# TensorE's products of constants left out of a token-routed attention and expert kernel

## The chip, the cores and the metric

The kernel runs on one core of a Trainium2 chip. The metric is the device time of one execution in microseconds (us). Before the change it is 237.27 us, the median of three runs (237.05 to 241.19).

## The reference, cut to what matters

1024 tokens of 256 values pass through two stages, each with a residual sum. The first picks one of four small experts by the token's id, with the context tensor as all three of its weights. The second is a mixture of eight experts, two for each token, and one shared expert.

```python
# stage 1: ctx = ctx_2048 (4, 256, 256); the expert of a token comes from its id
h = layernorm(x)
expert_ids = minimum(clip(token_ids, 0, 12499) // 3125, 3)
for e in range(4):
    y = (silu(h @ ctx[e].T) * (h @ ctx[e].T)) @ ctx[e].T
    out = where(expert_ids == e, y, out)
x = x + out
# stage 2
h = layernorm(x)
w, idx = top_k(softmax(h @ gate_w), 2); w = w / w.sum()
for e in range(8):
    out2 += comb[:, e] * ((silu(h @ gate[e]) * (h @ up[e])) @ down[e])
x = x + out2 + shared_expert(h)
```

## The kernel before

The five engines have programs of their own, written out by hand and tied together with semaphores. Every float32 product is made of three products of a high and a low part (`product`, L1131), so each weight chunk has to be split in a high and a low part first. ScalarE (ACT) makes high parts (L522); GpSimd (POOL) makes low parts (`low_part`, L439) and for some chunks the high ones too (`high_part`, L428); VectorE (DVE) makes the low parts of activations and of the first two chunks (`low`, L706).

1. *Ordering stage* (0 to about 17 us). DVE counts the tokens of each of the four experts, and TensorE turns the counts into positions: three small products (L1148 to L1150), then eight with a one-hot matrix that give each row's number (L1158, awaits `o_put` and `o_hot`). POOL then gathers the rows in their new order (`fetch`, L407), with a power on POOL between them (L416). TensorE transposes the context weights (L1168, 16 transposes, awaits the load of the context) and, when DVE has `put_st` ready, moves the layernorm's statistics to the new order with 16 products of the float32 one-hot matrix (L1173, awaits `o_put_st`). DVE makes scale and shift of them (L809, L811).
2. *First expert stage* (to about 55 us), six pairs of tiles, `PAIRS`, in the written order of each engine: normalize (ACT for even pairs, L564; DVE for odd ones, `norm1`, L828), `x_turn`, `up`, `a_turn`, `down`. On DVE the order is `x_low(0)`, `norm1(1)`, `chunk_low(0)`, `gated(0)`, `x_low(1)`, `chunk_low(1)`, `norm1(3)` (two instructions of L828), `a_low(0)`, and so on: `a_low(0)` releases the second part of `down(0)` on TensorE. On POOL the eight gathers of rows are followed by `high_part` and `low_part` of chunks 2 to 7, and between the chunks by `root2(q)` (L445), which waits for DVE's second statistics.
3. *Shared expert and routing* (to about 94 us): six tiles of the shared expert, the gate, the choice of two experts, and scatters of the rows to memory (L453).
4. *Routed tiles* (from about 94 us): 23 tiles, each loaded by SP (`load_x`, L332) after the tile before has been turned (`fx_turn`), multiplied on TensorE, and stored. SP issues in one order: `load_x(0)`, chunk 12, `load_x(1)`, chunk 13, and so on; a chunk's load waits for POOL's low part of the chunk that held its buffer. The high part of chunks 12 and later is made by ACT behind the first routed tiles, POOL's low part follows it, and POOL goes on with chunks 18 to 26.

`warm(n)` (L1141) makes n products of the constant `ones` with itself (128x128 by 128x512 bf16) into `ps_xT`, which nobody reads. It is called ahead of the offsets (5), ahead of the row numbers (6), behind them (12), behind the transposes of the context (5), behind the statistics (5) and between the last shared tile's `f_down(5)` and the first routed tile's `fx_turn(LEAD)` (6): 39 products.

Of the kernel before, what the change touches and what calls it, by code (L numbers as in the profile page):

```python
# [15 lines left out]
P = 128  # L16
# [4 lines left out]
def xattn_moe_ffn(nc, x, token_ids, ctx_w, gate_w, base_gate_up, base_down, expert_gate_up, expert_down, out):  # L21
# [53 lines left out]
    with ExitStack() as ctx:  # L75
        def sb(name, shape, dt=F32):
            return ctx.enter_context(nc.sbuf_tensor(name, shape, dt))

        def psum(name, cols):
            return ctx.enter_context(nc.psum_tensor(name, [P, cols], F32))  # L80
# [27 lines left out]
        ones = sb("ones", [P, P], BF16)  # L108
# [96 lines left out]
        ps_xT = psum("ps_xT", HALF)  # L205
# [308 lines left out]
        def _(act):  # L514
# [79 lines left out]
            def norm_high(q):  # L594
                act.wait_ge(r_xT, q)
                (hi, _), c = x2_cols(mains[q][-1] if q == 4 else mains[q][0])
                n = len(mains[q]) * D
                high(hi[:, c:c + n], ps_x2[:, 0:n], r_xh)
# [518 lines left out]
        def _(pe):  # L1117
            m = nc.tensor.matmul
# [16 lines left out]
            def cols(pair, at):  # L1135
                return [t[:, at:at + P] for t in pair]

            def warm(n):

                for _ in range(n):  # L1140
                    m(ps_xT[:, :], ones[:, :], ones[:, :].unsqueeze(1).to_broadcast([P, 4, P]), start=True, stop=True)  # L1141

            pe.wait_ge(k_ones, 1)
            warm(5)

            pe.wait_ge(k_sort, 3)
            pe.wait_ge(o_cum, 1)
# [2 lines left out]
            m(begins_ps, ones[:, :], upto_e[:, :], start=True, stop=True).then_inc(o_off, 1)  # L1150

            warm(6)
            pe.wait_ge(o_put, 1)
            for i in range(NT):
                if i % (NT // 2) == 0:
                    pe.wait_ge(o_hot, 1 + i // (NT // 2))
                last = m(row_ps, hot_b[:, i, :], put_no[:, i, :, :], start=i == 0, stop=i == NT - 1)  # L1158
            last.then_inc(o_no, 1)
            warm(12)  # L1160

            pe.wait_ge(k_id, 2)
            pe.wait_ge(ld_ctx, 16)
            for k in range(KC):
# [2 lines left out]
                    c = r if k == 0 else r % 4  # L1167
                    last = nc.tensor.transpose(bank[:, c * P:(c + 1) * P], ctx_raw[:, r, k * P:(k + 1) * P], ident[:, :])  # L1168
                last.then_inc(c_T, 1)
            warm(5)  # L1170
            pe.wait_ge(o_put_st, 1)
            for i in range(NT):
                last = m(stat_ps, hot_p[:, i, :], put_st[:, i, :, :], start=i == 0, stop=i == NT - 1)  # L1173
            last.then_inc(o_st, 1)
            warm(5)

            def x_turn(q):
                for s, i in enumerate(PAIRS[q]):
# [80 lines left out]
            def fx_turn(t):  # L1259
                n = moved_tile(t)  # L1260
                if isinstance(t, int) and t >= T_R1:
                    src = xa[:, LEAD + t - T_R1, :]
                else:
                    pe.wait_ge(f_in, (n + 1) * 16)
                    src = x_in
                turn(ps_xT, src, KC).then_inc(f_xT, 1)
# [18 lines left out]
            def f_down(t, col, *free):  # L1285
                pe.wait_ge(f_ah, t + 1)
                pe.wait_ge(*free)
                at = lambda k: col + (KC * GU + k * D)
                product(ps_dn[:, 0:D], lambda k: cols((aT_hi, aT_lo), k * P),
                        lambda k: (w_hi[:, ds(at(k), D)], w_lo[:, ds(at(k), D)]), FC, f_al, t + 1).then_inc(f_dn, 1)  # L1290
# [68 lines left out]
            f_down(4, 0, f_add, 4)  # L1359
            f_turn(5)  # L1360
            f_down(5, 0, f_add, 5)
            warm(6)
            fx_turn(LEAD)

            pe.wait_ge(t_ready, 1)
# [68 lines left out]
```

## Time and profile before

| | |
|---|---|
| median of 3 runs | 237.27 us (237.05 to 241.19) |
| the profiled execution | 237.01 us, of which its span is 235.0 us |
| TensorE (PE) busy | 203.9 us, 87% of the span |
| TensorE's weight loads (PEld) busy | 172.5 us, 73% |
| GpSimd (POOL) busy | 161.0 us, 69% |
| VectorE (DVE) busy | 115.8 us, 49% |
| ScalarE (ACT) busy | 96.5 us, 41% |
| mean granted TensorE clock | 0.954 of full speed |
| HBM traffic over the span | 132 GB/s |

All times inside an execution count from the start of its span. A granted clock of 1.00 is 2.4 GHz and one of 0.50 is 1.2 GHz. PE is TensorE's products, PEld its weight loads, SP the engine that issues most of the DMAs. "x5" means five instructions in one row, and an entry in square brackets is the time that the engine sat idle before them and what it waited for. Ends of products are modelled, so rows that follow each other overlap a little; distances are taken from start to start. A busy share says little here, since the stages have different limits: the chain of work that ended last tells which engine set the time where.

### The profile page before, as it was taken

The page shows a single profiled execution, that of the slowest core. Times are in us where ns is not written, and L with a number is a line of the kernel's source. Part 1 is how long each engine was busy: PE and PEld are TensorE (multiplying, and loading weights), DVE is VectorE, ACT ScalarE, POOL GpSimd, SP SyncE. Part 2 cuts the span into 40 slices and gives each one's busy share as a digit, 9 for nine tenths or more (in the row PEclk, how much of TensorE's full clock was granted, in tenths as well). Part 3 has the DMA queues.
Part 4 walks back from the last instruction along what each step waited for, and adds up shares of the span by engine and source line. Part 5 has one row for each costly group of instructions (what it writes and reads, how often), then busy time and mean ns, then how long its engine had stood idle before and what let it go on. Part 6 is the DMA issues. An engine that isn't in the chain of part 4 may idle for free.

```text
span 235.0 us, 4680 instructions
## 1 busy us (share of the span) xinstructions
PE 203.9 (87%) x1252; PEld 172.5 (73%) x1253; DVE 115.8 (49%) x311; ACT 96.5 (41%) x187; POOL 161.0 (69%) x135
## 2 busy tenths in 40 slices
PE   6985599999779996799999999999989999999330
PEld 1454498798669884587889988898878898889230
DVE  3955947867946657232334333342332442428810
ACT  2774335454523453236753344334334334343100
POOL 5387990899975763928988998999970275734530
PEclk9999979999967999999999999999999999999955
DMA  5983627022241371554766344341221154431210
GB/s 183 362 284 101 237 89 244 8 89 92 89 156 68 114 265 49 197 206 137 230 183 211 135 155 148 142 134 51 61 67 42 48 156 124 144 112 63 73 67 0
DMA packets 19515, 31.22 MB, mean 133 GB/s; under 512 B 2640, under 2 KB 14672, under 8 KB 19504
## 3 DMA queue, kind: packets, MB, share of 16 engines
q1 hardware_dynamic: 14624, 18.62, 24.3%
q0 software_dynamic: 3744, 11.41, 14.9%
q10 hardware_dynamic: 1136, 1.06, 1.5%
q8 instruction: 6, 0.10, 0.2%
q14 instruction: 5, 0.04, 0.1%
HBM read 22.82 MB, written 8.26 MB: 132 GB/s over the span
## 4 chain that ended last, share of the span: by engine, by line
PE 38%; POOL 31%; DVE 14%; issue 6%; ACT 3%; DMA 3%; ACTq 1%; DVEq 1%; POOLq 1%; SPq 0%
PE ps_up L1131 19%; POOL w_lo L439 14%; POOL w_hi L428 11%; PE ps_dn L1131 11%; PE ps_at L1122 3%; POOL raw L470 2%; DVE xres L1068 2%; DMA io<-rows_in 1%; DVE xa L828 1%; PE ps_xT L1122 1%; POOL io L407 1%; DMA ids<-in_itok_BxS_dram 1%; DVE aT_lo L706 1%; DVE pick L900 1%; PE ps_rt L1235 1%
## 5 line engine op out<-in xcount | busy, mean ns | idle before, releaser
L439 POOL TENSOR_TENSOR w_lo<-raw,w_hi 128x1024 fp32r<-128x1024 f32 x25 | 59.6, 2390 | 11.6 <-ACT w_hi L522 5.7
L706 DVE TENSOR_TENSOR aT_lo<-ps_at,aT_hi 128x512 fp32r<-128x512 f32 (+1 forms) x37 | 25.2, 682 | 48.0 <-ACT aT_hi L522 48.0
L1131 PE MATMUL ps_up<-w_lo,xT_hi 128*128 (+2 forms) x126 | 39.9, 398 | 3.4 <-ACT xT_hi L522 1.5
L931 DVE TENSOR_TENSOR hid<-hid,ps_up 128x512 f32<-128x512 f32 x31 | 21.3, 687 | 36.8 <-PE ps_up L1131 36.7
L1131 PE MATMUL ps_up<-w_hi,xT_lo 128*128 (+2 forms) x126 | 36.8, 373 | 0.5 <-DVE xT_lo L706 0.5
L1131 PE MATMUL ps_up<-w_hi,xT_hi 128*128 (+2 forms) x126 | 36.7, 373 | 0.0
L428 POOL TENSOR_TENSOR w_hi<-raw,zeros 128x1024 fp32r<-128x1024 f32 x15 | 35.9, 2396 | 0.8 <-issue 0.7
L1131 PE MATMUL ps_dn<-w_hi,aT_lo 128*128 (+1 forms) x146 | 26.2, 298 | 6.7 <-DVE aT_lo L706 6.7
L1131 PE MATMUL ps_dn<-w_lo,aT_hi 128*128 (+1 forms) x146 | 27.6, 307 | 1.4 <-ACT aT_hi L522 1.4
L606 ACT ACTIVATE hid<-ps_up 128x512 f32<-128x512 f32 x31 | 18.6, 598 | 23.5 <-PE ps_up L1131 23.5
L502 POOL DMA_INDIRECT raw<-rows_done,slots x16 | 15.3, 956 | 17.9 <-issue 16.0
L1131 PEld LDWEIGHTS ps_dn<-w_hi,aT_lo 128*128 128x128 f32 x146 | 21.7, 202 | 7.5 <-DVE aT_lo L706 7.5
L1131 PEld LDWEIGHTS ps_up<-w_lo,xT_hi 128*128 128x128 f32 x126 | 21.3, 191 | 7.3 <-issue 4.9
L1131 PEld LDWEIGHTS ps_up<-w_hi,xT_lo 128*128 128x128 f32 x126 | 22.9, 188 | 4.9 <-DVE xT_lo L706 0.7
L522 ACT ACTIVATE aT_hi<-ps_at 128x512 fp32r<-128x512 f32 (+1 forms) x37 | 21.9, 592 | 11.1 <-PE ps_at L1122 8.3
L1131 PEld LDWEIGHTS ps_up<-w_hi,xT_hi 128*128 128x128 f32 x126 | 22.9, 188 | 4.4
L1131 PE MATMUL ps_dn<-w_hi,aT_hi 128*128 (+1 forms) x146 | 25.6, 293 | 0.0
L1122 PE MATMUL ps_at<-ident,hid 128*128 128x128 f32 x146 | 22.7, 278 | 2.7 <-DVE hid L931 1.7
L522 ACT ACTIVATE xT_hi<-ps_xT 128x256 fp32r<-128x256 f32 (+1 forms) x31 | 12.9, 418 | 27.0 <-PE ps_xT L1122 27.0
L1131 PEld LDWEIGHTS ps_dn<-w_lo,aT_hi 128*128 128x128 f32 x146 | 21.2, 195 | 2.8 <-ACT aT_hi L522 2.1
L1131 PEld LDWEIGHTS ps_dn<-w_hi,aT_hi 128*128 128x128 f32 x146 | 21.8, 203 | 0.0
L453 POOL DMA_INDIRECT rows_in<-xa,slots x16 | 15.6, 972 | 6.2 <-issue 4.0
(212 smaller groups left out, 282.6 us busy)
## 6 DMA issues: line engine op xcount, KB each, us to landing
raw<-_ffn_expert_gate_up_dram SPq DMA_DIRECT2D x10, 512.0 KB, 3.4
raw<-_ffn_expert_gate_up_dram POOLq DMA_DIRECT2D x6, 512.0 KB, 3.7
io<-rows_in SPq DMA_DIRECT2D x23, 128.0 KB, 2.1
rows_done<-io SPq DMA_DIRECT2D x23, 128.0 KB
raw<-n_L_ffn_expert_down_dram SPq DMA_DIRECT2D x5, 512.0 KB, 3.4
raw<-n_L_ffn_expert_down_dram POOLq DMA_DIRECT2D x3, 512.0 KB, 3.9
raw<-in_ctx_dram SPq DMA_DIRECT2D x1, 1024.0 KB, 8.3
raw<-_L_ffn_base_gate_up_dram SPq DMA_DIRECT2D x2, 512.0 KB, 9.4
```

What stands on the lines that cost most here:

```text
L428: g.tensor_tensor(w_hi[:, w:w + CH].rearrange("p (f d) -> p f d", d=D), raw[:, (h % RAW) * CH:(h % RAW + 1) * CH].rearrange("p (f d) -> p ...
L439: g.tensor_tensor(w_lo[:, w:w + CH], raw[:, (h % RAW) * CH:(h % RAW + 1) * CH], w_hi[:, w:w + CH], ALU.subtract).then_inc(w_los, 1)
L453: g.indirect_dma_start(out=xs[:, :], in_=xa[:, i, :], in_offset=None, out_offset=bass.IndirectOffsetOnAxis(ap=slots[:, i, k:k + 1].bitcast ...
L470: g.dma_start(raw_slot(h), chunk_src(h)).then_inc(ld_late[h % RAW], 16)
L502: g.indirect_dma_start(out=got[:, TOPK * i + k, :], out_offset=None, in_=ys[0:RT_TILES * P, :], in_offset=bass.IndirectOffsetOnAxis(ap=slo ...
L522: a.activation(out, src, ACT.Copy).then_inc(done, 1)
L606: a.activation(hid[:, 0:I], ps_up[:, 0:I], ACT.Silu).then_inc(f_silu, 1)
L706: v.tensor_tensor(out, src, hi, ALU.subtract).then_inc(done, 1)
L931: v.tensor_tensor(hid[:, 0:I], hid[:, 0:I], ps_up[:, I:GU], ALU.mult).then_inc(f_act, 1)
L1068: v.scalar_tensor_tensor(out=xres[:, i, :], in0=got[:, TOPK * i + k, :], scalar=share[:, k, i:i + 1], in1=xres[:, i, :], op0=ALU.mult, op1 ...
L1122: last = nc.tensor.transpose(dst[:, k * P:(k + 1) * P], src[:, k * P:(k + 1) * P], ident[:, :])
L1131: last = m(dst, lhs(k)[a], rhs(k)[b], start=(n == 0 and k == 0), stop=(n == len(parts) - 1 and k == ks - 1))
```

## The change

The helper `warm` and its six calls are left out. No other instruction, wait or buffer changes.

```diff
-            def warm(n):
-
-                for _ in range(n):
-                    m(ps_xT[:, :], ones[:, :], ones[:, :].unsqueeze(1).to_broadcast([P, 4, P]), start=True, stop=True)
-
             pe.wait_ge(k_ones, 1)
-            warm(5)
 
             pe.wait_ge(k_sort, 3)
             pe.wait_ge(o_cum, 1)
...
-            warm(6)
             pe.wait_ge(o_put, 1)
...
             last.then_inc(o_no, 1)
-            warm(12)
 
             pe.wait_ge(k_id, 2)
             pe.wait_ge(ld_ctx, 16)
...
                 last.then_inc(c_T, 1)
-            warm(5)
             pe.wait_ge(o_put_st, 1)
             for i in range(NT):
                 last = m(stat_ps, hot_p[:, i, :], put_st[:, i, :, :], start=i == 0, stop=i == NT - 1)
             last.then_inc(o_st, 1)
-            warm(5)
...
             f_down(5, 0, f_add, 5)
-            warm(6)
             fx_turn(LEAD)
```

## Rows read from the trace of the kernel before

**Rows 1.** The page: the chain that ended last, by line

```profile
PE ps_up L1131 19%; POOL w_lo L439 14%; POOL w_hi L428 11%; PE ps_dn L1131 11%; PE ps_at L1122 3%; POOL raw L470 2%; DVE xres L1068 2%; DMA io<-rows_in 1%; DVE xa L828 1%; PE ps_xT L1122 1%; POOL io L407 1%; DMA ids<-in_itok_BxS_dram 1%; DVE aT_lo L706 1%; DVE pick L900 1%; PE ps_rt L1235 1%
```

**Rows 2.** The same chain in order of time (start, length, what), 12 to 28

```profile
12.44 1.71 POOL stat L416
...
20.42 1.48 PE ps_up L1131 x10
...
24.97 3.38 DVE xa L828 x2
```

**Rows 3.** The same chain, 93 to 96

```profile
93.77 1.31 PE ps_xT L1141 x6
```

**Rows 4.** The timeline of the ordering stage (start, length, engine, line, instruction)

```profile
4.62 2.72 PE L1141 MATMUL ps_xT<-ones 128*128 128x512 bf16 x6
...
10.81 1.04 PE L1168 MATMUL ps_up<-ident,raw 128*128 128x128 f32 x8
...
12.55 1.24 PE L1141 MATMUL ps_xT<-ones 128*128 128x512 bf16 x5
...
14.64 1.96 PE L1173 MATMUL ps_dn<-hid,xres 128*128 128x22 f32 x16 [0.85 <-DVE hid L803]
...
17.05 1.09 ACT L564 ACTIVATE io<-io,shift,scale 128x256 f32<-128x256 f32 x2 [1.11 <-DVE shift L811]
```

**Rows 5.** PE by stretches: busy, instructions, granted clock, DMA share, GB/s

```profile
0.00:4.00 4.00, 2.31 (x5) 1.00 0.39 101
...
28.00:32.00 4.00, 3.00 (x14) 0.63 0.11 25
32.00:36.00 4.00, 4.00 (x34) 0.94 0.30 115
```

**Rows 6.** The timeline of PE where it waits, and at both clocks

```profile
29.00 0.80 PE L1131 MATMUL ps_dn<-w_hi,aT_lo 128*128 128x256 f32 x2 [2.29 <-DVE aT_lo L706]
...
30.03 0.63 PE L1131 MATMUL ps_dn<-w_lo,aT_hi 128*128 128x256 f32 x2
30.45 0.63 PE L1131 MATMUL ps_dn<-w_hi,aT_lo 128*128 128x256 f32 x2
...
34.88 0.40 PE L1131 MATMUL ps_dn<-w_lo,aT_hi 128*128 x2
35.12 0.40 PE L1131 MATMUL ps_dn<-w_hi,aT_lo 128*128 x2
...
89.90 0.66 PE L1122 MATMUL ps_at<-ident,hid 128*128 128x128 f32 x4 [1.04 <-DVE hid L931]
```

**Rows 7.** The timelines of DVE and POOL, 23 to 60

```profile
23.76 1.22 DVE L706 TENSOR_TENSOR w_lo<-raw,w_hi 128x1024 fp32r<-128x1024 f32 x1
...
25.21 3.14 DVE L828 TENSOR_SCALAR xa<-xres,scale,shift 128x256 f32<-128x256 f32 x1
...
25.82 2.37 POOL L428 TENSOR_TENSOR w_hi<-raw,zeros 128x1024 fp32r<-128x1024 f32 x1
28.27 2.37 POOL L439 TENSOR_TENSOR w_lo<-raw,w_hi 128x1024 fp32r<-128x1024 f32 x1
...
28.27 0.68 DVE L706 TENSOR_TENSOR aT_lo<-ps_at,aT_hi 128x512 fp32r<-128x512 f32 x1
...
41.95 0.57 POOL L445 TENSOR_TENSOR rstd<-veps,neg_half 128x1 f32<-128x1 f32 x1 [6.45 <-DVE veps L876]
...
56.70 2.38 POOL L439 TENSOR_TENSOR w_lo<-raw,w_hi 128x1024 fp32r<-128x1024 f32 x1
...
58.12 1.02 DVE L902 TENSOR_TENSOR hot_e<-iota,pick 128x48 f32<-128x48 f32 x1
...
64.83 0.19 DVE L902 TENSOR_TENSOR hot_e<-iota,pick 128x32 f32<-128x32 f32 x1
```

**Rows 8.** The timeline of SP ahead of the first routed tiles

```profile
94.44 0.34 SPq L308 DMA_DIRECT2D raw<-_ffn_expert_gate_up_dram  x1
...
96.02 0.34 SPq L332 DMA_DIRECT2D io<-rows_in  x1
```

## The prediction

> **What bounds the kernel now.** I read the page first, then the chain that ended last in order of time, then the timelines of the places where that chain touches the changed lines, and last the granted clock by stretches. The page's shares say that TensorE is busy 87% of the span, but the chain is shared [rows 1]: TensorE's `up` and `down` products hold 30% of it, POOL's splits of weights 25%. So a change on TensorE counts only in those stretches in which the chain runs through it. In the ordering stage it runs through POOL's gathers and its power, and touches TensorE at the 16 statistics products and then at `up(0)` [rows 2, 4]. It then sits on DVE in `norm1(3)` for 3.38 us [rows 2], returns to TensorE, and reaches POOL at 41.95, where POOL has waited 6.45 us for DVE's statistics [rows 7]: whatever delay arrives there goes on into the rest. Later it passes straight through the last six of the removed products, 1.31 us at 93.77 [rows 3]. So of the six calls one lies on the chain and five lie beside it.
>
> **The five calls of the ordering stage: their own time.** They cost nothing now. The reader is to see waits behind them: after the fourth call (12.55 to 13.79) TensorE still waits 0.85 us for DVE before the statistics [rows 4]; the fifth ends about when ACT's first normalized tile arrives, which the first `x_turn` needs anyway [rows 4]. The twelve ahead of the transposes may hold those back by a few tenths, but ACT and DVE come to the transposed weights through other waits, and the chain goes by POOL's power, which ends at 14.15 (12.44 + 1.71) [rows 2]. I take 0 for all five; the bounds are 0 and a gain of 0.3.
>
 Without them the stage offers TensorE only short pieces of work, and I take the lower level from the start until well behind `up(0)`. What that costs: the same kind of pair of 256-column products is 0.42 us apart at the lower level (30.03 to 30.45) and 0.24 at the upper (34.88 to 35.12) [rows 6], a factor of 1.75. The 16 statistics products take 1.96 us [rows 4]; by that factor 3.4, so +1.5 (bounds 0, if they are limited by something other than the clock, and +2.0, doubled). The part of `up(0)` on the chain is ten products, 1.48 us [rows 2], five pairs at 0.18 more each: +0.9 (bounds 0 and +1.5). The 16 transposes get longer too, but eight of them take 1.04 now [rows 4], so all 16 at twice that end about 4.2 us after 10.81, at 15.0 in the worst case against a statistics start at 14.64; I take 0, bound +0.4. DVE thus comes to the middle of the stage 2.4 us later, bounds 0 and 3.9.
>
> The Trainium skill (TensorE: Matmul & The Clock Gate, "What's actually happening") says that the throttled state is the default and that activity releases it. The distances in [rows 4] agree; by that rule the change gives up what the products were buying, which is the +2.4 above.
>
> **Where the 2.4 us arrive.** They meet a stall. In the trace the second instruction of `norm1(3)` starts at 25.21 and takes 3.14 us; it ends at 28.35, while POOL's split, from 25.82 for 2.37 us, ends at 28.19 [rows 7]. It looks like an instruction of DVE that is held until POOL's is done. A second place shows it: L902 takes 1.02 us from 58.12 and ends at 59.14, POOL's split from 56.70 ends at 59.08, and the same line takes 0.19 elsewhere [rows 7]. So part of the delay could be slept off in that stall. But the stall is one of a row of them: POOL's gathers depend on the row numbers, not on TensorE's statistics until late, so POOL's splits stay at 25.82 and 28.27 while DVE comes later. `chunk_low(1)`, now at 23.76, would start at 26.2, inside the first split, and it has two inputs from the same memory, like L902. My working: it is held to 28.19, takes its 1.22 us, to 29.4; POOL's next split then runs 2.37 us, to 31.8; `norm1(3)` gets through there, and `a_low(0)`, now at 28.27, starts at 31.9, +3.6. Against it stands the clock: before, TensorE's 2.29 us of waiting are followed by 3.4 us at 1.2 GHz ((1 - 0.63) x 2 x 4 = 3.0 in the stretch to 32, and (1 - 0.94) x 2 x 4 = 0.5 in the next) [rows 5, 6], which cost 1.7. After the change TensorE, running slower, is at work in much of that time, and may have come up to the upper level when `a_low(0)` arrives: -1.7, bounds -1.7 and 0. The stage's sum is +1.9, bounds -1.7 (all of the delay slept off and the clock up) and +3.6 for this case.
>
> The Trainium skill (SBUF — State Buffer, "Who interferes with whom") says that VectorE and GpSimd share one pair of ports under an exclusive lock held for the whole instruction, and that a VectorE instruction with two inputs in SBUF contends too. The two stalled rows agree; by it `chunk_low(1)` would indeed be held, and each further instruction of `norm1` would be open to another wait, which is the second rival below.
>
> **The six products ahead of the first routed tile.** They are 1.31 us of the chain [rows 3], and the turn behind them has its rows in time (its load was issued long before). That is the ceiling of the gain. SP takes some back: the load of chunk 12 goes out at 94.44 when POOL frees its buffer, whatever TensorE does, and the second tile's row load stands behind it, at 96.02 [rows 8]; it can't move up by the full 1.31. What hides the rest is that the second tile's turn has other work ahead of it on TensorE. I take a gain of 1.0; bounds 0 and 1.31. Does TensorE slow down there? The granted clock fell after a wait of 2.29 us [rows 5, 6]; before these products the row with a wait has 1.04 [rows 6], and without them the next is about as long as ACT's copy. I take no fall.
>
> **The sum**, against the profiled execution's 237.01 us (235.0 of span and 2.0 around it, 0.26 below the median of 237.27): 237.0 + 1.9 - 1.0 = 237.9 us.
>
> **The rivals.**
> 1. *Everything is slept off*: `norm1(3)` and `a_low(0)` end with the same split of POOL as before, or TensorE comes up to speed without the products. For it speaks the 2.9 us of stall (3.14 less the 0.24 by which the first of the two holds up the second, 24.97 to 25.21 [rows 2, 7]), more than the 2.4 of delay; against it that three instructions must now pass at one gap of POOL's. Then 237.0 - 1.0 = 236.0, and 234.3 where the 1.7 of the clock is won too.
> 2. *A slower kernel by one more hold*: the two instructions of `norm1(3)` are let through at two different gaps of POOL's. POOL has splits of two chunks there, four in a row, so another 2.4 us can be lost; TensorE then waits over 3 us, longer than the wait after which the clock fell [rows 6], and the 1.7 are not won back. 237.9 + 2.4 + 1.7 = 242.0, 2.0% above the median. It decides from the point where `chunk_low(1)` comes after POOL's first split has begun, a delay of 2.1 us (25.82 - 23.76). Against it: DVE's second instruction can already stand ready when the first leaves.
> 3. *The clock falls ahead of the routed tiles*: three shorter waits in a row could do what one long one did. Each 3.4 us at the lower level costs 1.7: 239.6, and 241.3 if it lasts twice that. Against it: a wait of 1.04 there brought no fall with the products still to come.
>
> **How the numbers follow.** The forecast has 0.45, the first rival 0.23, the second 0.25, the third 0.07. About 2% is what a measurement of this kernel can tell from no change: 232.5 and 242.0. Half of the second rival's cases and a fifth of the third's end above that, 0.14 in all with what else may go wrong; below 232.5 I leave 0.02; between them 0.84. The range, 235.3 to 241.6, leaves out the best of the first rival and the upper half of the second, about 2 in 10. The likeliest case's own range is 236.0 (its stage at +0.2 with a gain of 1.2) to 239.6 (+3.6 - 1.0).
>
> **What would show it.** The L1173 products at 3 us or more, ending near 18; the granted clock or the distances of pairs at 0.42 in `up(0)`; `chunk_low(1)` longer than 1.22 and ending with a split of POOL's; `a_low(0)` at 30.9 to 32 (near 28.3 is the first rival, past 33 the second); POOL's power at L445 at 42 to 45; and then, at the first routed tile, a lead 1.0 smaller than the lag there. The forecast is wrong if TensorE runs at the upper level in the ordering stage without the products, if POOL's splits move with DVE, or if the last turn has to wait for its rows.

## The result, and the profile of the kernel after

The kernel after takes 241.41 us (median of six, 239.64 to 242.32), beside 238.44 us for the kernel before in the same comparison (median of six, 236.72 to 242.00): a ratio of 1.015, interval 1.008 to 1.022. The forecast was 237.9 us in a range of 235.3 to 241.6, so the time lies at the very edge of the range, 3.5 us above the value named. The executions of the kernel before fall into two groups (237.27, 237.05 and 236.72; 239.61, 241.19 and 242.00), and those of the kernel after lie all with the upper one. The ratio sets them against the four shorter ones of the kernel before. That there are two groups turns out to be the heart of the case.

| | before | after |
|---|---|---|
| the profiled execution | 237.01 us, span 235.0 | 242.08 us, span 239.9 |
| PE busy | 203.9 us, 87% | 198.9 us, 83% |
| POOL busy | 161.0 us, 69% | 160.3 us, 67% |
| DVE busy | 115.8 us, 49% | 118.6 us, 49% |
| mean granted TensorE clock | 0.954 | 0.928 |

The page of the kernel after, the chain that ended last by line (beside [rows 1]):

```profile
PE ps_up L1131 34%; PE ps_dn L1131 19%; PE ps_at L1122 5%; PE ps_xT L1122 3%; POOL w_lo L439 3%; POOL w_hi L428 2%; DVE xa L828 2%; DVE xres L1068 2%; DMA io<-rows_in 2%; POOL io L407 1%; DMA ids<-in_itok_BxS_dram 1%; DVE w_lo L706 1%; DVE aT_lo L706 1%; DVE pick L900 1%; DVE hid L931 1%
```

TensorE's `up` and `down` now hold 53% of the chain instead of 30%, POOL's splits 5% instead of 25%. POOL has had to wait for the first stage, and the chain passes by TensorE.

The timeline of PE in the ordering stage of the kernel after (start, length, engine, line, instruction, idle time before it). Here L1160 is the transposes of the context (L1168 before) and L1164 the statistics (L1173 before); the lines ahead of 1135 are those of the kernel before.

```profile
10.23 1.94 PE L1160 MATMUL ps_up<-ident,raw 128*128 128x128 f32 x8 [1.95 <-DMA raw<-in_ctx_dram]
...
14.84 1.96 PE L1164 MATMUL ps_dn<-hid,xres 128*128 128x22 f32 x16 [0.96 <-DVE hid L803]
17.91 1.18 PE L1122 MATMUL ps_xT<-ident,io 128*128 128x128 f32 x4 [1.10 <-ACT io L564]
19.86 0.77 PE L1131 MATMUL ps_up<-w_lo,xT_hi 128*128 128x256 f32 x2 [0.78 <-ACT xT_hi L522]
...
21.64 0.63 PE L1131 MATMUL ps_up<-w_lo,xT_hi 128*128 128x256 f32 x2
22.07 0.63 PE L1131 MATMUL ps_up<-w_hi,xT_lo 128*128 128x256 f32 x2
```

The transposes run at 1.2 GHz (eight in 1.94 us instead of 1.04). The statistics take 1.96 us as in [rows 4], and `up(0)` has pairs 0.43 apart, the lower level of [rows 6]. PE by stretches (busy, instructions, granted clock, DMA share, GB/s; beside [rows 5]):

```profile
16.00:20.00 4.00, 2.12 (x13) 0.68 0.88 324
20.00:24.00 4.00, 3.98 (x16) 0.50 0.48 132
24.00:28.00 4.00, 3.13 (x22) 0.97 0.46 167
28.00:32.00 4.00, 0.04 (x1) 0.89 0.60 175
32.00:36.00 4.00, 2.59 (x12) 0.50 0.22 87
```

From 28 to 32 us TensorE does nothing. The timelines of DVE and POOL show what it waits for (beside [rows 7]), first DVE's:

```profile
23.79 0.69 DVE L838 TENSOR_TENSOR hid<-hid,ps_up 128x512 f32<-128x512 f32 x1 [1.45 <-ACT hid L574]
...
25.25 2.81 DVE L706 TENSOR_TENSOR w_lo<-raw,w_hi 128x1024 fp32r<-128x1024 f32 x1
27.99 4.77 DVE L828 TENSOR_SCALAR xa<-xres,scale,shift 128x256 f32<-128x256 f32 x2
32.68 0.68 DVE L706 TENSOR_TENSOR aT_lo<-ps_at,aT_hi 128x512 fp32r<-128x512 f32 x1
```

and POOL's, same execution:

```profile
21.03 1.00 POOL L407 DMA_INDIRECT xres<-in_x_dram,row_no  x1 [0.30 <-issue]
...
24.56 2.41 POOL L428 TENSOR_TENSOR w_hi<-raw,zeros 128x1024 fp32r<-128x1024 f32 x1
27.05 3.21 POOL L439 TENSOR_TENSOR w_lo<-raw,w_hi 128x1024 fp32r<-128x1024 f32 x1
30.22 2.39 POOL L428 TENSOR_TENSOR w_hi<-raw,zeros 128x1024 fp32r<-128x1024 f32 x1
...
46.80 0.57 POOL L445 TENSOR_TENSOR rstd<-veps,neg_half 128x1 f32<-128x1 f32 x1 [11.75 <-DVE veps L876]
```

`chunk_low(1)` comes inside POOL's first split, is held and takes 2.81 us instead of 1.22. Both instructions of `norm1(3)` are then held, 4.77 us for the two (2.43 for the first alone), where before the first passed and only the second waited. `a_low(0)` comes at 32.68, 4.41 us later than in [rows 7], and POOL reaches its power at 46.80 instead of 41.95. The span grows by as much (239.9 - 235.0 = 4.9), but not in one piece: ahead of the first routed tile the lag is down to 3.61 us (96.16 beside 92.55 for the same `down`), and the first routed `up` brings it back to 4.92. Two things ahead of the first hold are not of the kind that was forecast: POOL's first split starts at 24.56, 1.26 us *earlier* than before, and the sixth gather behind its power takes 1.00 us, where the same gather took 2.15 in the kernel before.

At the place of the last six products, ahead of the first routed tile, PE's timeline of the kernel after reads (beside [rows 3] and [rows 6]):

```profile
93.50 0.66 PE L1122 MATMUL ps_at<-ident,hid 128*128 128x128 f32 x4 [1.03 <-DVE hid L931]
94.84 0.74 PE L1131 MATMUL ps_dn<-w_lo,aT_hi 128*128 128x256 f32 x4 [0.69 <-ACT aT_hi L522]
96.16 1.22 PE L1131 MATMUL ps_dn<-w_hi,aT_lo 128*128 128x256 f32 x4 [0.57 <-DVE aT_lo L706]
...
99.41 1.22 PE L1131 MATMUL ps_up<-w_lo,xT_hi 128*128 x2 [0.75 <-ACT xT_hi L522]
```

The clock falls after three short waits (1.03, 0.69 and 0.57 us), ahead of the place where the six products stood, and the first routed `up` runs at 1.2 GHz.

### The profile page after: what moved, and what is told of

It is laid out like the page before. It is cut to its first block, busy times and chain, and to the rows that moved or that the text cites. A ratio compares the mean times of both kernels' runs of the same rounds, so it can differ in the third digit from the quotient of the medians.

```text
span 239.9 us, 4602 instructions
## 1 busy us (share of the span) xinstructions
PE 198.9 (83%) x1213; PEld 173.2 (72%) x1214; DVE 118.6 (49%) x311; ACT 96.6 (40%) x187; POOL 160.3 (67%) x135
## 4 chain that ended last, share of the span: by engine, by line
PE 64%; DVE 14%; POOL 8%; ACT 3%; issue 3%; DMA 3%; ACTq 1%; SPq 0%; DVEq 0%; POOLq 0%
PE ps_up L1131 34%; PE ps_dn L1131 19%; PE ps_at L1122 5%; PE ps_xT L1122 3%; POOL w_lo L439 3%; POOL w_hi L428 2%; DVE xa L828 2%; DVE xres L1068 2%; DMA io<-rows_in 2%; POOL io L407 1%; DMA ids<-in_itok_BxS_dram 1%; DVE w_lo L706 1%; DVE aT_lo L706 1%; DVE pick L900 1%; DVE hid L931 1%
## 5 line engine op out<-in xcount | busy, mean ns | idle before, releaser
L439 POOL TENSOR_TENSOR w_lo<-raw,w_hi 128x1024 fp32r<-128x1024 f32 x25 | 60.4, 2420 | 13.2 <-ACT w_hi L522 7.2
L1131 PE MATMUL ps_up<-w_lo,xT_hi 128*128 (+2 forms) x126 | 41.4, 412 | 2.3 <-ACT xT_hi L522 1.5
L1131 PE MATMUL ps_up<-w_hi,xT_lo 128*128 (+2 forms) x126 | 38.1, 385 | 0.0
L1131 PE MATMUL ps_up<-w_hi,xT_hi 128*128 (+2 forms) x126 | 37.9, 383 | 0.0
L1131 PEld LDWEIGHTS ps_up<-w_hi,xT_lo 128*128 128x128 f32 x126 | 24.0, 198 | 4.8 <-DVE xT_lo L706 0.3
L1131 PEld LDWEIGHTS ps_up<-w_hi,xT_hi 128*128 128x128 f32 x126 | 23.9, 197 | 4.4
L1131 PEld LDWEIGHTS ps_up<-w_lo,xT_hi 128*128 128x128 f32 x126 | 22.4, 202 | 6.5 <-issue 3.9
L616 ACT ACTIVATE io<-ps_dn 128x256 f32<-128x256 f32 x23 | 8.8, 383 | 26.3 <-PE ps_dn L1131 26.3
```

The costliest lines, as they stand in the source:

```text
L439: g.tensor_tensor(w_lo[:, w:w + CH], raw[:, (h % RAW) * CH:(h % RAW + 1) * CH], w_hi[:, w:w + CH], ALU.subtract).then_inc(w_los, 1)
L616: a.activation(y_out, ps_dn[:, 0:D], ACT.Copy).then_inc(f_y, 1)
L1131: last = m(dst, lhs(k)[a], rhs(k)[b], start=(n == 0 and k == 0), stop=(n == len(parts) - 1 and k == ks - 1))
```

## The experiments

Below, "two holds" means that both instructions of `norm1(3)` are held by POOL's splits, as after, and "one hold" that only the second is, as in the profile before. POOL's power at L445 comes at 41.95 to 43.18 with one and at 46.61 to 47.87 with two. Each group of runs shares a chip and runs of the kernel before on it.

**Which of the calls carries the loss?** The last call alone, and the five of the ordering stage alone, were left out of the kernel before.

```diff
             f_down(5, 0, f_add, 5)
-            warm(6)
             fx_turn(LEAD)
```

> The kernel before with only the six products ahead of the first routed tile left out. Theory A (the granted clock falls in the three short waits of the last shared tile once these products are gone, as in the changed kernel, where it read 0.50 from 95.97 on): the first routed tile's twelve products take 4 to 4.6 us instead of 3.03, and the time is 0.3 to 1.5 us above before. Theory B (the products only cost their own 1.31 us there, and the fall in the changed kernel came from its shifted times): the granted clock stays at 1.00 and the time is 1.0 to 1.3 us below before.

```diff
             pe.wait_ge(k_ones, 1)
-            warm(5)
...
-            warm(6)
             pe.wait_ge(o_put, 1)
...
             last.then_inc(o_no, 1)
-            warm(12)
...
                 last.then_inc(c_T, 1)
-            warm(5)
...
             last.then_inc(o_st, 1)
-            warm(5)
```

> The kernel before with only the five calls of the ordering stage left out. Theory A (the delay comes from VectorE's instructions held by GpSimd's splits, once up(0) runs at 1.2 GHz): chunk_low(1) takes 2.8 us instead of 1.22, the two instructions of norm1(3) take 2.4 us each, a_low(0) starts near 32.7, GpSimd's power at L445 near 46.8 instead of 41.95, and the time is 3 to 5 us above before. Theory B (most of the changed kernel's loss lies at the routed tiles): below 1.5 us above before.

Measured: 241.55 us (239.14 to 242.16), ratio 0.9995 (0.997 to 1.002), without the last call; 241.98 us (240.63 to 243.53), ratio 1.001 (0.998 to 1.005), without the ordering calls. Neither loses anything, since the kernel before itself takes 241.71 us on this chip (23 executions, 240.04 to 244.24). Both profiles have two holds, even e1's, which keeps every ordering product: `a_low(0)` at 32.47 and 32.83. So the first theories had their rows right (e1's twelve routed products take 4.64 us at the lower clock, e2 has both holds) and the time wrong, since the kernel before is mostly on the course of two holds too. One term of the forecast does show in e2, the statistics at 1.2 GHz:

```profile
14.71 3.61 PE L1169 MATMUL ps_dn<-hid,xres 128*128 128x22 f32 x16 [0.86 <-DVE hid L803]
```

The 1.65 us by which it is longer bring DVE later into the same holds, and cost nothing in the end.

**What if the holds are taken away?** POOL's splits of its first chunks were made to wait until all five instructions of `norm1` are done, the two of `norm1(3)` and the single one of `norm1(5)` behind them included, in the kernel after (e3) and in the kernel before (e4).

```diff
             made_high = [0]
...
+            pool.wait_ge(a_xn_dve, 5)
             for n, h in enumerate(POOL_CH):
                 pool.wait_ge(ld_raw[h], 16)
```

> The changed kernel with one wait more: GpSimd begins its splits of chunks 2 to 7 only when all five instructions of VectorE's norm1 are done. Theory A (holds): the instructions of norm1 take 0.4 us each and chunk_low(1) 1.22, a_low(0) starts near 27 to 28, and the time falls 3 to 5 us below the changed kernel, to about that of before or below. Theory B (the loss is TensorE's slower clock itself, holds or not): no more than 1.5 us below the changed kernel.

> The kernel before with the same wait on GpSimd. Theory A: norm1(3) no longer takes 3.38 us, a_low(0) starts near 25.5, TensorE's wait of 2.29 us and the fall of its clock at 29 go away, GpSimd's power at L445 comes 2.5 to 4 us sooner, near 38 to 39.5, and the time is 2 to 4 us below before. Theory B (GpSimd's later splits take the gain back, since its two chunks now end near 37 to 38 behind the power's turn): within 1 us of before.

Measured on the chip of e1 and e2: 235.91 us (234.54 to 240.70), ratio 0.975 (0.971 to 0.979), with the products left out, and 234.78 us (232.97 to 239.60), ratio 0.970 (0.965 to 0.974), with them. In e3 `norm1(3)` passes at once, on DVE's timeline

```profile
25.07 1.22 DVE L707 TENSOR_TENSOR w_lo<-raw,w_hi 128x1024 fp32r<-128x1024 f32 x1
26.20 0.73 DVE L829 TENSOR_SCALAR xa<-xres,scale,shift 128x256 f32<-128x256 f32 x2
26.85 0.69 DVE L707 TENSOR_TENSOR aT_lo<-ps_at,aT_hi 128x512 fp32r<-128x512 f32 x1
```

and POOL, which starts its splits only at 29.55, is still at its power earlier than in the first profile, at 41.55 beside 41.95. In e4 the power comes at 42.72, not at the 38 to 39.5 that was expected. The wait is worth 6.9 us in the kernel before (241.71 - 234.78). Beside the profile of the unchanged kernel with two holds (f1 below, on another chip) e4 is 4.0 us ahead at POOL's power (42.72 beside 46.69) and 5.6 over the span (234.1 beside 239.7); what gives the rest behind the power was not followed up. Without holds the removed products are worth about 1 us (235.91 - 234.78), in intervals that overlap.

**Is it the change at all?** Both kernels unchanged, on another chip, beside eleven further executions of the kernel before (241.21 us, 236.50 to 243.85).

> The kernel before, unchanged, beside the others of this call on one chip. Theory A (the kernel before has two courses, by whether TensorE's clock is still at the upper level through up(0)): its profile shows either the first course (a_low(0) near 28.3, 235 to 237 us) or that of the changed kernel (chunk_low(1) and norm1(3) held, a_low(0) near 32.5, 240 to 242 us), and nothing between. Theory B (the kernel before always takes the first course, and slower times have other causes): a_low(0) near 28.3 whatever the time.

> The changed kernel, unchanged, beside the others of this call. Theory A: always the held course, a_low(0) at 32.5 to 33, 240 to 242.5 us, so that its distance from before is 4 us where before takes its first course and near nothing where before takes the held one. Theory B: 2.5 to 3.5 us above before in any case.

Measured: the kernel before 241.51 us (236.63 to 243.26), the kernel after 241.87 us (240.21 to 243.21). The two are the same within their spread. The profile of the kernel *before* now has two holds; POOL's timeline

```profile
20.82 1.00 POOL L407 DMA_INDIRECT xres<-in_x_dram,row_no  x1 [0.30 <-issue]
...
24.37 2.38 POOL L428 TENSOR_TENSOR w_hi<-raw,zeros 128x1024 fp32r<-128x1024 f32 x1
...
46.69 0.57 POOL L445 TENSOR_TENSOR rstd<-veps,neg_half 128x1 f32<-128x1 f32 x1 [11.85 <-DVE veps L876]
```

and DVE's

```profile
20.90 1.22 DVE L706 TENSOR_TENSOR w_lo<-raw,w_hi 128x1024 fp32r<-128x1024 f32 x1
...
25.03 2.82 DVE L706 TENSOR_TENSOR w_lo<-raw,w_hi 128x1024 fp32r<-128x1024 f32 x1
27.77 4.78 DVE L828 TENSOR_SCALAR xa<-xres,scale,shift 128x256 f32<-128x256 f32 x2
```

have the lengths of the rows of the kernel after to 0.03 us and stand 0.1 to 0.2 us ahead of them; f2's rows, of the kernel after on the same chip, start within 0.02 us of them up to `norm1(3)`. Over all comparisons 6 of the 57 executions of the kernel before lie under 238 us, three of them in the first comparison; of the twelve of the kernel after none does, too few to tell whether the change moves the odds.

**Is it the clock in `up(0)`?** In f1 and in the kernel after `up(0)` ran at 1.2 GHz, in the first profile at 2.4. So the kernel before was given further products that keep the clock up there.

```diff
             x_turn(0)
+            warm(4, ps_x2)
             pe.wait_ge(c_los, 2 * KC)
             pe.wait_ge(o_tabs, 2)
             up(0)
...
                     if n == 1:
+                        if low_ready == (a_xl, 1) and not held_done:
+                            held_done.append(1)
+                            warm(3, ps_x2)
                         pe.wait_ge(*low_ready)
```

> The kernel before with seven products more, in TensorE's two waits ahead of and inside up(0) (four and three, into a bank that nobody reads then), so that it has no wait longer than a few tenths from the statistics to the end of up(0). Theory A (the clock at up(0) decides over the holds): the pairs of up(0) stay 0.24 us apart, a_low(0) starts near 28.3, and the time is 236 to 237.5 us whatever the unchanged kernel does beside it. Theory B (the holds come by themselves): the held course as often as in the unchanged kernel.

Measured: 241.08 us (240.21 to 242.06). The clock holds, `gated(0)` on DVE comes at 22.83 instead of f1's 23.57, and nothing is won. `chunk_low(1)` is ready at 24.03, while POOL is in its last gather (from 23.70), and is held until the first split, from 24.68, is done:

```profile
24.03 4.13 DVE L706 TENSOR_TENSOR w_lo<-raw,w_hi 128x1024 fp32r<-128x1024 f32 x1
28.08 4.77 DVE L828 TENSOR_SCALAR xa<-xres,scale,shift 128x256 f32<-128x256 f32 x2
```

The theory that the clock decides over the holds falls. What stands beside the number of holds in every profile so far in which POOL's order is untouched is the sixth gather: 2.15 us and a split at 25.82 in the first profile with one hold, 1.00 and splits at 24.37 to 24.68 in e1, f1, f2, f3 and after. It starts 0.08 to 0.10 us ahead of DVE's `chunk_low(0)` in all of these; in e2, where `chunk_low(0)` comes 1.7 us behind it, it takes 0.96, with two holds. As only one of these profiles has the long gather, this was put to the test.

**Forcing the course.** The sixth gather was made to wait until `chunk_low(0)` is done, which costs POOL about what the hold did: in the kernel before (g1), in the kernel after (g2) and in e1's kernel (g3). On this chip the kernel before takes 242.16 us (eleven executions, 240.89 to 244.09).

```diff
             for i in items[3:]:
...
+                if i == items[8]:
+                    pool.wait_ge(w_los_dve, 1)
                 fetch(i)
```

> The kernel before, products and all; POOL's sixth of the eight row gathers after the power waits until DVE's chunk_low(0) is done, so that it cannot slip in ahead of it. Theory (two courses, picked at the sixth gather): the gather starts near 22.2, POOL's first split near 25.8 as in the first profile instead of 24.4, chunk_low(1) takes its 1.2 us ahead of it, one instruction of norm1(3) is held and not two; all executions lie with the lower group of the kernel before, 236.5 to 237.7, ratio near 0.98. Rival (the course is set elsewhere, say by the clock or the chip): the times stay spread over 236.5 to 244 like before's, ratio 1.00.

> The same wait in the kernel after, so that both kernels can be compared in one course. Theory: the removed products cost something of their own beside the course: chunk_low(1) comes near 25 because up(0) runs at 1.2 GHz, ends near 26.3 and pushes POOL's split back by about half a us; with the lower clock at the routed tiles the time is 1 to 1.5 us above the kernel before with this wait, 238 to 239. Rival A (all of the change's cost was the course): equal to the kernel before with this wait within 0.5 us. Rival B (the delay of up(0) brings the second hold back by itself): a_low(0) near 32.5 again and 240 to 242.

> The kernel before with the wait of the sixth gather and without the six products ahead of the first routed tile alone. If the clock falls there without them it costs as much as or more than the 1.3 us that the products take: 237 to 238, equal to or up to 1 us above the kernel before with this wait. If the clock holds (the forecast's step): 1.0 us below it, near 236.

Measured: g1 237.45 us (235.30 to 239.46), ratio 0.978 (0.973 to 0.984); g2 242.16 us (239.42 to 243.22), ratio 0.997 (0.991 to 1.003); g3 237.14 us (236.74 to 241.00), ratio 0.979 (0.975 to 0.984). Making POOL wait takes 4.7 us off the kernel before, in a wider spread than the 236.5 to 237.7 that was expected. In g1 the first instruction of `norm1(3)` is through before POOL's split begins; DVE's timeline, then POOL's:

```profile
25.04 1.22 DVE L708 TENSOR_TENSOR w_lo<-raw,w_hi 128x1024 fp32r<-128x1024 f32 x1
26.17 3.46 DVE L830 TENSOR_SCALAR xa<-xres,scale,shift 128x256 f32<-128x256 f32 x2
29.55 0.68 DVE L708 TENSOR_TENSOR aT_lo<-ps_at,aT_hi 128x512 fp32r<-128x512 f32 x1
```

```profile
22.70 0.95 POOL L407 DMA_INDIRECT xres<-in_x_dram,row_no  x1 [1.90 <-DVE w_lo L708]
...
27.11 2.35 POOL L430 TENSOR_TENSOR w_hi<-raw,zeros 128x1024 fp32r<-128x1024 f32 x1
```

In g2 the same wait doesn't help. PE's, DVE's and POOL's timelines:

```profile
14.62 3.61 PE L1166 MATMUL ps_dn<-hid,xres 128*128 128x22 f32 x16 [0.53 <-DVE hid L805]
```

```profile
27.80 4.88 DVE L830 TENSOR_SCALAR xa<-xres,scale,shift 128x256 f32<-128x256 f32 x2
32.60 0.68 DVE L708 TENSOR_TENSOR aT_lo<-ps_at,aT_hi 128x512 fp32r<-128x512 f32 x1
```

```profile
27.53 2.59 POOL L430 TENSOR_TENSOR w_hi<-raw,zeros 128x1024 fp32r<-128x1024 f32 x1
...
47.87 0.57 POOL L447 TENSOR_TENSOR rstd<-veps,neg_half 128x1 f32<-128x1 f32 x1 [10.50 <-DVE veps L878]
```

Without the products the statistics take 3.61 us (L1175 takes 1.96 in g1), `norm1(3)` comes 0.27 us after the split has begun instead of 0.94 before, and the second hold is back. POOL's power stands at 47.87 beside g1's 43.18, 4.7 us, as much as the two medians are apart (the profiled executions themselves are 3.1 apart, 240.6 and 237.5 of span, since g1's is its longest). So the removed products have a price of 4.7 us here, and none where the kernel has two holds anyway. That g2's other five executions ran as its profile did is inferred from their times, none under 239.4. Rival B of the expectation came out, not the value that it put first. The last call, g3 beside g1, makes no difference that these runs can tell in this course either (237.14 beside 237.45).

**What is left when both are mended.** POOL's wait of e3 and e4, and in place of the six products ahead of the first routed tile four and three in waits of the last shared tile: in the kernel before (f4, on the chip of f1) and in the kernel after, where only the ordering calls are then left out (g4, on that of g1).

```diff
             f_down(4, 0, f_add, 4)
+            warm(4)
             f_turn(5)
+            warm(3)
             f_down(5, 0, f_add, 5)
-            warm(6)
             fx_turn(LEAD)
```

> The kernel before with GpSimd's wait for norm1, and with the six products ahead of the first routed tile replaced by seven inside TensorE's waits of the last shared tile (four ahead of f_turn(5), three ahead of f_down(5)). Theory A (these keep the clock up there and cost nothing on the chain): the granted clock stays at 1.00 from 88 to 100, fx_turn(LEAD) follows f_down(5) at once, and the time is 0.8 to 1.3 us below the kernel with GpSimd's wait alone, 233.5 to 234. Theory B (the clock falls anyway in the waits that are left): 0 to 1.5 us above it.

> The kernel after with POOL's splits waiting for norm1(3), and with four and three products put into TensorE's waits inside the last shared tile: the calls of the ordering stage are the only ones still left out. No hold, no fall of the clock at the routed tiles. If the ordering calls are worth their 0.9 us in up(0): 234.5, some 0.8 above the kernel before with the same two edits (233.7 on another chip). If they are worth nothing without the holds: 233.7. If statistics and up(0) both run at 1.2 GHz and all of it passes on: 236.

Measured: f4 233.68 us (232.04 to 235.03), beside 241.21 of the kernel before, the fastest version here and faster than both kernels; g4 235.09 us (233.64 to 237.80), ratio 0.970 (0.965 to 0.975). In f4 the second part of `f_down(5)` and the first routed turn run at 2.4 GHz, and the next bound comes into sight, PE's timeline:

```profile
90.24 0.74 PE L1132 MATMUL ps_dn<-w_hi,aT_lo 128*128 128x256 f32 x4 [0.58 <-DVE aT_lo L707]
...
91.30 0.38 PE L1123 MATMUL ps_xT<-ident,io 128*128 128x128 f32 x2
...
96.09 0.44 PE L1123 MATMUL ps_xT<-ident,io 128*128 128x128 f32 x2 [0.67 <-DMA io<-rows_in]
```

The second routed tile now waits for its rows. The 1.4 us between f4 and g4 are medians of two chips; with the 1.1 between e4 and e3 they put the products, where nothing is held, at about 1 us, which these runs don't separate from nothing. How much of f4's lead over e4 comes from the spread stays open in the same way.

## Why the prediction was wrong

**What bounds the kernel, and where the delay arrives:** right. `norm1(3)`, `a_low(0)` and POOL's wait at L445 are the place: of the 4.9 us by which the span grows 4.85 stand at L445. But 1.2 of them are gone by the last shared tile, behind a stretch in which the kernel before had the lower clock for longer (0.82, 0.50 and 0.82 in the stretches from 64 to 76 us; 0.57 in the one from 72 to 76 after), and 1.3 are lost anew at the first routed tile.

**The statistics, +1.5:** a size that is there or not. Of the six profiled kernels without the ordering products three show 3.61 us (e2, g2, g4: +1.65) and three 1.96 (after, e3, f2); all eight with them show 1.96. In the profile after the term was 0, a bound that the prediction kept; TensorE at the upper level here without the products is also one of the signs that it named for being wrong.

**`up(0)`, +0.9:** `gated(0)` came 1.24 us later (23.79 beside 22.55 before), 0.20 of it from the later start of the statistics (14.84 beside 14.64), so 1.0. But the products don't buy it each time: of the seven profiles with the ordering calls as they were, only before and g3 kept the upper level through `up(0)`; in e1, e4, f4 and g1 it fell inside `up(0)`, and in f1 all of `up(0)` ran at 1.2 GHz.

**"POOL's splits stay at 25.82 and 28.27":** this is the step that failed. They moved to 24.56 and 27.05. The prediction had set POOL's splits moving with DVE as a sign that it is wrong; here they moved the other way, and not by the change: the sixth gather took 1.00 us instead of 2.15 (and the eighth 0.95 instead of 1.26), as it did in f1's profile of the kernel before and, to judge by the times, in most of its executions. The row of 2.15 us stood in the trace beside neighbours of 0.96, next to a `chunk_low(0)` that started 0.10 us later, and it was not read. The prediction took one execution of two possible ones for the kernel; of the three times shown the third, 241.19, lay 1.7% above the others, and that was not asked about either.

**The hold of `chunk_low(1)` and one gap for `norm1(3)`:** the hold was right (2.81 us, by a split that came earlier). That both instructions of `norm1(3)` would get through at one gap was wrong; each was held at its own, the step that the second rival had the other way, with a chance of 0.25 and 242.0 us. `a_low(0)` came at 32.68, just short of the 33 set for that rival, since the splits it waited for were 1.26 us earlier. The Trainium skill (SBUF — State Buffer, "Who interferes with whom") says that who issues first holds the shared ports for the whole instruction, and that this order decides who blocks; g1 and g2, where the first of the two came 0.94 us ahead of the split and passed or 0.27 behind it and was held, agree; the second, held in g1 too, is taken up in the last section.

**The clock won back, -1.7:** wrong. TensorE waited 5.38 us ahead of `down(0)`'s second part instead of 2.29, and the clock was at 0.50 from 32 to 36. The lag grew by 0.44 from `a_low(0)` (4.41) to POOL's power (4.85) where 1.7 were to be won.

**The last call, -1.0, "no fall":** wrong: the clock fell in three shorter waits in a row, as the third rival had it. Beside the first profile, where the clock held up to there, 1.3 us were lost: from `down` to the end of the first routed `up` it took 6.53 us (92.55 to 99.08), 1.31 of them the products, before and 7.84 (96.16 to 104.00) after, so the lower clock cost 2.6, within the 1.7 to 3.4 that the rival set. But its presumption that the products would prevent the fall isn't borne out. With the call in its place three profiles keep the clock there (before, e4, f3) and three show the fall ahead of it (e2, f1, g1); without it all six do that have no other products nearby (after, e1, e3, f2, g2, g3). The chain in order of time, first of e1, without the call, then of f1, with it, gives the account:

```profile
95.95 2.07 PE ps_dn L1131 x8
98.02 0.44 PE ps_xT L1122 x2
...
99.20 4.64 PE ps_up L1131 x12
```

```profile
96.07 2.07 PE ps_dn L1131 x8
98.14 1.99 PE ps_xT L1141 x6
...
101.10 3.03 PE ps_up L1131 x12
```

In both the clock has fallen ahead of the call's place. With the products it takes 8.06 us from `down` to the end of `up` (101.10 + 3.03 - 96.07), without them 7.89: the 1.99 us that they take come back as 1.61 in `up` and 0.21 in the turn (0.23 at the upper level). Where the clock has fallen, such a product finds that already decided when it runs.

**The sum:** between the two profiled executions (237.01 and 242.08) the stage that was put at +1.9 came to 4.85 at POOL's power, and what follows, put at -1.0, to +0.2. And 237.9 was made on an execution with one hold, and the change measured on a mixture. Against the executions with two holds (f1 and its neighbours, 241.2 to 241.5) the kernel after, 241.87, is as good as unchanged; against one hold in g1 the price is the second rival's.

## What to carry to other kernels

Before a profile of one execution is taken for the kernel, look whether its times fall in two groups and which instruction is unlike its neighbours of the same shape; a race between two engines may pick the course, and it can outweigh the change. Where VectorE's short instructions stand on the path and POOL's long ones beside them, try to let POOL wait for the short ones: that was worth 3% here (6.9 us), more than the products of constants in any comparison (4.7 at most). Products that are to keep TensorE's clock up can do so only ahead of its fall; the six behind it came out about even in f1 beside e1. With products in the waits ahead of it the clock held in f4 and g4, but it held in before, e4 and f3 without them too, so that these did it is not shown.

## What was not expected of the hardware

A gather's issue on POOL took 2.15, 2.13 and 2.14 us (before, e4, f4) when `chunk_low(0)`, with two inputs in SBUF, started 0.08 to 0.10 us behind it, and 1.00 in f1 and in the kernel after with starts 0.08 and 0.09 apart (in e1, f2 and f3 likewise). The recorded starts don't tell which way it goes; what does was not found. The Trainium skill (SBUF — State Buffer, "Who interferes with whom") says that a VectorE instruction with two SBUF inputs contends with a GpSimd instruction that reads SBUF. The 2.15 us would agree if the gather's issue reads its row numbers, which lie in SBUF, in that way; the 1.00 shows that it is not so each time.

Of two `norm1(3)` instructions back to back the first can pass and the second be held though POOL's split is recorded to start later than it (in g1 the split at 27.11, the pair from 26.17, 3.46 us for both): POOL's eighth gather was still running then. And in f3 `chunk_low(1)`, 0.33 us behind the start of that gather, was not let through, while in the first profile it passed at 23.76, 0.48 us behind the start of the seventh (23.28). At which moments of a gather VectorE gets through was not tried.
